# Two-row bias matmuls of an attention kernel padded with zeros to 64 rows

## What was changed

The bias matmuls take 64 rows in place of 2: rows 0 to 63 for the first head and 64 to 127 for the second, where the second had rows 32 and 33. Their selector and moving tiles are zero beyond the two live rows; the moving tile is cleared once before the loop. The rows of the second head move from partition 32 to 64 in the tiles that make them.

```diff
-    dma("sync", auxsel[0:2, :], auxsel_i.ap()[0:2, :])
-    dma("sync", auxsel[32:34, :], auxsel_i.ap()[2:4, :])
+    dma("sync", auxsel[:, :], auxsel_i.ap())
...
-                    dma("gpsimd", M2V[hh * 32 + r:hh * 32 + r + 1, 0:2048],
+                    dma("gpsimd", M2V[hh * 64 + r:hh * 64 + r + 1, 0:2048],
...
-            mm(PP[b2][0:34, :], wredge_sb[64:128, 0:34],
+            mm(PP[b2][0:66, :], wredge_sb[64:128, 0:66],
...
-                    mm(pa[:, lo - q0:hi - q0], auxsel[0:2, v * 128:v * 128 + 128],
-                       auxt[pr][0:2, lo:hi], False, last)
+                    mm(pa[:, lo - q0:hi - q0], auxsel[0:64, v * 128:v * 128 + 128],
+                       auxt[pr][0:64, lo:hi], False, last)
                     mm(pa[:, 512 + lo - q0:512 + hi - q0],
-                       auxsel[32:34, v * 128:v * 128 + 128],
-                       auxt[pr][32:34, lo:hi], False, last)
+                       auxsel[64:128, v * 128:v * 128 + 128],
+                       auxt[pr][64:128, lo:hi], False, last)
...
+        vop(lambda E: E.memset(AXT[:, 0:4096], 0.0))
+        vdrain()
+        P.mark("vector", "sVe")
         steps0, st0 = prep_steps(0)
...
-    Rsel = np.array([[1.0] * 128, [0.0] * 128], dtype=BF)
-    Lsel = np.array([[0.0] * 128, [1.0] * 128], dtype=BF)
+    auxsel = np.zeros((128, 384), dtype=BF)
+    for r0 in (0, 64):
+        auxsel[r0 + 0, 0:128] = 1.0
+        auxsel[r0 + 1, 128:256] = 1.0
```

More of the change, by code:

```diff
@@ L143, in build_program @@
     iota_i = din("iota", [128, 16])
-    auxsel_i = din("auxsel_in", [4, 384], BF16)
+    auxsel_i = din("auxsel_in", [128, 384], BF16)
     ovr_i = din("ovr", [2, 128, 512], BF16)
@@ L174, in build_program @@
     wrpad2 = sbt("wrpad2", [128, 512], BF16)
-    wredge_sb = sbt("wredge_sb", [128, 36], BF16)
+    wredge_sb = sbt("wredge_sb", [128, 66], BF16)
     bredge_sb = sbt("bredge_sb", [128, 1], F32)
@@ L274, in build_program @@
     dma("sync", bredge_sb[0:2, 0:1], bredge_i.ap()[0:2])
-    dma("sync", bredge_sb[32:34, 0:1], bredge_i.ap()[2:4])
+    dma("sync", bredge_sb[64:66, 0:1], bredge_i.ap()[2:4])
     dma("sync", f32c[0:1, 3072:3584], brpad_i.ap())
     dma("gpsimd", wredge_sb[0:64, 0:2], wredge_i.ap()[:, 0:2], "sFw")
-    dma("gpsimd", wredge_sb[64:128, 32:34], wredge_i.ap()[:, 2:4], "sFw")
+    dma("gpsimd", wredge_sb[64:128, 64:66], wredge_i.ap()[:, 2:4], "sFw")
     for r0 in (0, 64):
@@ L292, in build_program @@
     vop(lambda E: E.memset(ones_bf[:, :], 1.0))
-    vop(lambda E: E.memset(wredge_sb[64:128, 0:32], 0.0))
+    vop(lambda E: E.memset(wredge_sb[64:128, 0:64], 0.0))
     vop(lambda E: E.tensor_scalar(bk8_sb[:, :], bk8_sb[:, :], 0.125, None, ALU.mult))
@@ L674, in edge_step @@
             vop(lambda E, b2=b2, jp=jp: E.scalar_tensor_tensor(
-                auxt[pr][32:34, jp * 512:(jp + 1) * 512], PP[b2][32:34, :],
-                bredge_sb[32:34, 0:1], M2V[32:34, jp * 512:(jp + 1) * 512],
+                auxt[pr][64:66, jp * 512:(jp + 1) * 512], PP[b2][64:66, :],
+                bredge_sb[64:66, 0:1], M2V[64:66, jp * 512:(jp + 1) * 512],
                 ALU.add, ALU.subtract))
@@ L1301, in _prep_core_inputs @@
     ovr = ovr.astype(BF)
-    Rsel = np.array([[1.0] * 128, [0.0] * 128], dtype=BF)
-    Lsel = np.array([[0.0] * 128, [1.0] * 128], dtype=BF)
-    Fsel = Rsel if qh == 0 else Lsel
-    auxsel = np.concatenate([Rsel, Lsel, Fsel], axis=1)
-    auxsel = np.concatenate([auxsel, auxsel], axis=0)
+    auxsel = np.zeros((128, 384), dtype=BF)
+    for r0 in (0, 64):
+        auxsel[r0 + 0, 0:128] = 1.0
+        auxsel[r0 + 1, 128:256] = 1.0
+        auxsel[r0 + (0 if qh == 0 else 1), 256:384] = 1.0
     xr = np.roll(np.asarray(x[b]), -2048 * qh, axis=0)
```

## What the kernel has to compute

```python
qkv = (x @ Wqkv.T + bqkv).reshape(b, s, h, 3 * hd)         # b 4, s 4096, h 16, hd 64
content = jnp.einsum('bhik,bhjk->bhij', q, k) / scale
offsets = jnp.clip(idx[None, :] - idx[:, None], -w, w) + w # w = 128
rp = jnp.einsum('bhik,rk->bhir', q, Wr) + br
pos = jnp.take_along_axis(rp, offsets, axis=-1)
attn = jax.nn.softmax(content + pos, axis=-1)
out = jnp.einsum('bhij,bhjk->bhik', attn, v)
x = x + out
...
up_r = jnp.einsum('th,reh->tre', xt, routed_up)            # experts of 512
act = gelu(up_r, approximate=False) * gate[:, :, None]
routed = jnp.einsum('tre,rhe->th', act, routed_down)
```

## Where the time went without the edit

| | |
|---|---|
| time, median of 2 runs | 5727.17 us (5726.22 to 5728.12) |
| profiled execution | 5741.79 us, span 5740.3 us |
| attention loop (1078 to 4110 us), PE / ACT / DVE busy | 2495.08 / 1194.82 / 873.26 us of 3032 us |
| granted TensorE clock in the loop | 0.50 |
| mean granted clock of each core, whole span | 0.637 to 0.646 |
| bias matmuls, writing PA / PB | x1072, 310.4 us busy / x1136, 310.4 us busy |
| PE waiting for PP tiles on DVE in the loop | 411.3 us, 121 times |

### Its profile

How to read it: one execution, slowest core, us unless ns; L and a number is a source line. 1 busy time by engine, 2 the same in 40 slices (tenths; PEclk the granted TensorE clock), 3 DMA queues, 4 the chain that set the end, 5 groups by cost and what they waited for, 6 DMA issues and landing times.

```text
span 5740.3 us, 58461 instructions; the slowest of 8 cores (5720.0 to 5740.3 us)
## 1 busy us (share of the span) xinstructions
PE 4079.0 (71%) x16557; PEld 1133.1 (20%) x16557; DVE 1943.1 (34%) x4058; ACT 1580.7 (28%) x1928; POOL 619.3 (11%) x1152
## 2 busy tenths in 40 slices
PE   2545441589687887887887878889619999149996
PEld 0212110112111111121121111111103333013332
DVE  1122323332332332322423323311264445454454
ACT  1212110334343343343343433444301111101110
POOL 2000001010010010110100101100101211002110
PEclk8877775555555555555555555555559999579998
DMA  6111120010011010000100110100203433104332
GB/s 142 63 41 59 38 65 32 20 36 17 19 41 30 15 31 26 28 23 20 38 15 25 37 28 20 29 5 1 30 1 59 68 65 59 44 16 69 64 59 59
DMA packets 127457, 220.64 MB, mean 38 GB/s; under 512 B 23278, under 2 KB 76914, under 8 KB 126132
## 3 DMA queue, kind: packets, MB, share of 16 engines
q0 software_dynamic: 105408, 187.08, 15.2%
q1 hardware_dynamic: 21748, 29.82, 1.5%
HBM read 235.73 MB, written 63.05 MB: 52 GB/s over the span
## 4 chain that ended last, share of the span: by engine, by line
PE 59%; DVE 15%; DMA 11%; issue 5%; ACT 4%; DVEq 3%; POOL 2%; ACTq 1%; POOLq 0%; SPq 0%
PE PP L247 23%; PE PA L247 10%; PE PV L247 9%; PE PD L247 8%; PE PB L247 8%; DMA rp_hbm<-big 4%; DVEq L257 3%; DMA k_hbm<-bfc 3%; DVE f32c L263 3%; PE PP L804 2%; DMA big<-v_hbm 1%; DVE big L726 1%; ACT bfc L445 1%; POOL rp_hbm L243 1%; DMA out<-f32c 1%
## 5 line engine op out<-in xcount | busy, mean ns | idle before, releaser
L247 PE MATMUL PP<-big 128*128 128x512 bf16 x5376 | 1301.2, 396 | 291.9 <-DVEq L257 112.7
L247 PEld LDWEIGHTS PP<-big 128*128 128x128 bf16 x5376 | 501.1, 100 | 1092.5 <-issue 643.1
L878 ACT ACTIVATE bfc<-PA 128x1024 bf16<-128x1024 f32 x344 | 352.4, 1024 | 802.1 <-PE PA L247 790.0
L247 PE MATMUL PD<-bfc,ones_bf 128*1 128x512 bf16 (+1 forms) x1516 | 473.4, 577 | 73.6 <-ACT bfc L380 49.3
L1219 DVE TENSOR_TENSOR f32s<-f32s,PP 128x512 f32<-128x512 f32 x544 | 374.1, 688 | 270.2 <-PE PP L247 270.2
L247 PE MATMUL PV<-bfc,big 128*64 128x512 bf16 x1376 | 437.8, 634 | 0.0
L878 ACT ACTIVATE bfc<-PB 128x1024 bf16<-128x1024 f32 x344 | 351.8, 1023 | 286.8 <-PE PB L247 285.3
L1180 ACT ACTIVATE f32c<-PP 128x512 f32<-128x512 f32 x256 | 152.9, 597 | 912.9 <-PE PP L247 911.2
L247 PE MATMUL PA<-f32s,big 64*128 64x512 bf16 x1024 | 317.3, 612 | 80.6 <-POOLq L92 77.4
L247 PE MATMUL PP<-f32s,ones_bf 64*1 64x512 bf16 (+1 forms) x256 | 71.4, 601 | 356.6 <-DVEq L257 356.6
L247 PE MATMUL PB<-f32s,big 64*128 64x512 bf16 x1024 | 312.0, 604 | 0.0
(11 more groups left out here) (175 smaller groups left out, 3143.8 us busy)
## 6 DMA issues: line engine op xcount, KB each, us to landing
big<-wupT POOLq DMA_DIRECT2D x288, 128.0 KB, 4.6
big<-wdnT POOLq DMA_DIRECT2D x144, 256.0 KB, 7.2
rp_hbm<-big POOLq DMA_DIRECT2D x256, 128.0 KB, 2.1
bfc<-rp_hbm POOLq DMA_DIRECT2D x256, 96.0 KB, 2.2
f32s<-xT POOLq DMA_DIRECT2D x64, 256.0 KB, 5.9
x_own<-xT POOLq DMA_DIRECT2D x32, 256.0 KB, 8.5
k_hbm<-bfc SPq DMA_DIRECT2D x64, 128.0 KB, 1.8
v_hbm<-bfc SPq DMA_DIRECT2D x32, 256.0 KB, 2.0
```

The lines of the kernel that those rows point to most:

```text
L247: E.matmul(d, l, r, start=st, stop=sp, tile_position=tp, skip_group_check=True), sem, 1)
L878: sop(lambda E, pa=pa, pc=pc: E.activation(pchunk[pc][:, :], pa[:, 0:1024], AF.Exp))
```

## Forecast, written ahead of the run

The prediction took TensorE to pace the attention loop, 3032 of 5740 us. Closer spacing, 110 us, gave 5617 us; a higher clock, about 420 us more, gave 5200 us, range 4880 to 5640 us.

## On the chip

The edit saved 8.5% of the run time.

The kernel after takes 0.9155 of the time of the one before (95% interval 0.9109 to 0.9201). On 5727.17 us that is 5243 us, 484 us less. The profiled execution took 5274.61 us, its span 5273.1 us. The plain medians (5358.68 us after, 5750.37 us before) include executions in which one die ran at a lower clock; the ratio leaves those out.

The account below looks back on a forecast made before the run.

Parts of the forecast that it names:

- That TensorE paces the loop and that its clock would rise in parts: Attention loop: TensorE, busy 2495 of 3032 us at clock 0.50, sets the pace; its clock rises in parts.
- how much of the array is in use: Attention loop: the low clock goes with little array use, 2 rows in the bias couple, 1 column in the sum couple.
- The first term: Scores to bias in the attention loop: 64-row couples follow after 0.40 us, not 0.55 us, at the same clock; 110 us.
- The second term: Attention loop outside the position-table steps: higher clock, pieces of about 1.3 us for 2.2 us; 720 us, about 420 us counted.
- That waits for VectorE and stretches at the lower level eat almost half: Attention loop: VectorE waits and stretches back at 0.50 cut the clock's 720 us to about 420 us.
- That the position-table steps keep their own pace: Attention loop, a quarter of the pieces: the steps' own chain stays at 4.67 us for two pieces.
- The way to the slower side: Bias matmuls: if 64-row weights could not load under the running couple, 2208 at 0.1 us cost 220 us, giving 5950 us.

## Review

### Why the prediction was right

The forecast was 5200 us (4880 to 5640 us); the kernel took 0.9155 of the time before, which is 5243 us on 5727.17 us. The main cause: the 62 zero rows per head raised TensorE's granted clock in the attention loop from 0.50 to a mean of 0.78. The loop went from 3025.2 to 2554.2 us, 471 us, which is the whole gain; with the bias put back on 2 rows, at the new partitions, the loop was at 0.50 again and the kernel at 1.0007 of the time before. By an estimate worked out below, some 380 of the 471 us go with the clock, and some 90 us with the bias couple following the scores more closely, which needs no higher clock.

- **That TensorE paces the loop and that its clock would rise in parts: right.** Before, every window of the loop is at 0.50, the last pair at 93% busy. After, couples at both levels stand side by side: 0.59 to 0.66 us each after an idle stretch of 2.01 us, 0.38 to 0.41 us later in the same pair. A stretch of the last pair had a mean of 0.85. The Trainium skill ("TensorE: Matmul & The Clock Gate", What's actually happening) says that the gate goes by how busy the engine has been; by busy time as the profile counts it, this trace does not bear that out, since the loop before was the busier one (2494 of 3025 us, for 1679 of 2554 us) and the slower-clocked.
- **The ground given for it, how much of the array is in use, with 2 rows in one couple and 1 column in another: half wrong, and here luck had a part.** The rows mattered, the columns hardly. The change added rows, so the forecast came out; by the same ground, widening the softmax-sum couple from 1 to 64 columns with the bias left at 2 rows was expected to take 5200 to 5300 us, and it took 0.9904 of the time before, its loop at 0.51. Narrowing the values couple from 64 columns to 1 left the clock at 0.79. Cutting that same couple from 128 rows to 2 per head took it to 0.57 and gave back 260 us of the 471 us, though the bias kept its 64 rows. Padding the bias to 32 rows per head gave 0.55, with the couples' spacing as before.
- **The first term, 110 us from closer spacing at the same clock: a little too large.** It took the 0.15 us that a 64-row couple gains behind a 64-row couple, and did not count the next switch. At the lower level, scores to bias went from 0.54 to 0.41 us, but bias to sum from 0.54 to 0.56 us, so a piece went from 2.17 to 2.06 us: 0.11 us, over the 800 pieces outside the position-table steps some 90 us (an estimate). The Trainium skill ("TensorEngine Tiling (Array Packing)", Key Properties) says that a change of tiling mode drains the engine; the trace agrees that couples of one shape follow closer (0.42 us from sum to values once both had 128 rows by 64 columns, 0.52 us else), and padding the bias took away only one such switch of a piece.
- **The second term, 420 us from the clock: near in size, not for all of its reasons.** It is what is left of the 471 us, some 380 us. The forecast took a piece at the higher level for 1.3 us, set by the exponential of 1.02 us; it turns in 1.19 us, and TensorE sets it: its couples follow without a gap (0.23, 0.31, 0.31 and 0.34 us) while ScalarE waits 0.16 us of each piece, and with the values couple on 1 column, which brings sum and values closer together, a piece turned in 1.06 us.
- **That waits for VectorE and stretches at the lower level eat almost half: right in size, half right in place.** If all 800 pieces outside the position-table steps had gone from 2.17 to 1.19 us, both terms together would have given 784 us there; they gave 469 us. The forecast had no sum for this loss, so the nearness of the size is in part luck. Stretches at the lower level were there, as foretold (138 of some 800 pieces had their sum couple at it). But of the rise in waits for VectorE (411.3 to 591.1 us in the loop) only 54 us lie outside the position-table steps, and waits for ScalarE, which the forecast did not name, rose by 143 us in the loop (41.7 to 184.8 us).
- **That the position-table steps keep their own pace: right.** From the first to the last of a pair's 16 steps the timelines show 545.0 us in seven pairs together before and 543.0 us after. Their chain (VectorE's add, a store to HBM of 2.0 to 2.2 us, the wait for it) turned in 4.67 us before and 4.76 us after for two pieces, so a granted clock of 0.74 to 0.79 in these stretches, where it had been 0.50, bought nothing there.
- **The way to the slower side, weight loads laid bare at 64 rows: did not happen.** At the higher level a bias couple starts 0.23 us after its scores couple (3415.55 to 3415.78 us), both of 64 rows, where 0.1 us of bare load per matmul would have shown.

### What to carry to other kernels

Read the granted clock of a stretch beside its busy share: a stretch that was 93% busy at 0.50 was not at its limit here. A piece of the loop turned in 2.17 us at that level and in 1.19 us at the higher one. In such a stretch look for matmuls with few contraction rows; padding them with zero rows added no matmul and streamed no more columns here, and took 8.5% off the kernel, while filling output columns hardly moved the clock. Then see what stands next: here still TensorE, with the exponential close behind (1.02 of 1.19 us), and a store-and-reload chain that the higher clock did not shorten (4.67 us before, 4.76 us after). And before a rise in waiting is counted as a loss, see where it lies: 125.6 us of the 179.8 us that TensorE waited longer for VectorE lie beside that chain, where TensorE only reached the same wait sooner.

### What was not expected of the hardware

- Output columns had hardly a visible part in the clock: with the bias on 64 rows and both the sum and the values couple on 1 column per head the loop held 0.79; with the bias on 2 rows and both on 64 columns it had 0.51.
- The step was not one of all or nothing: 2, 32 and 64 rows per head in the bias gave mean clocks of 0.50, 0.55 and 0.78 in the loop. At 64 rows the couples also follow closer, and the two are not separated between 32 and 64.
- Nor do the rows held by the four couples settle it alone: with the bias on 64 rows and the values couple on 2 they held as many rows as before, and the mean clock was 0.57 where it had been 0.50. Why stays open.
- At the lower level a couple follows one of its own shape after 0.38 to 0.42 us and one of another shape after 0.52 to 0.59 us; making the sum and the values couple of one shape, with nothing else changed, gained 71.4 us of the loop.
